# Attention of a two-layer kernel: row sums and contexts on 64x128 row tiles

**Profiler page.** The page is one execution under the profiler, slowest core; times in us unless marked ns, Lnnn a source line. Parts: engine busy times, 40 slices in busy tenths (PEclk is TensorE's granted clock), DMA queues, the critical chain, the costliest instruction groups (busy, mean ns, idle before and its releaser), DMA issues.

```text
span 3525.9 us, 58430 instructions; the slowest of 8 cores (3513.1 to 3525.9 us)
## 1 busy us (share of the span) xinstructions
PE 3207.3 (91%) x22828; PEld 1325.2 (38%) x22828; DVE 2327.4 (66%) x4108; ACT 1972.3 (56%) x2327; POOL 42.1 (1%) x83
## 2 busy tenths in 40 slices
PE   6998979999989999989669889799999899999896
PEld 3333344444443333323333333444444433333233
DVE  5766586544657777767557665965446577777675
ACT  3888652000249999973138886510002599999721
POOL 0000000000000000000000000000000000000000
PEclk9999989999999999999879999899999999999998
DMA  6010015220001110033460010152200011100334
GB/s 155 23 29 26 23 29 96 44 48 1 1 15 23 36 30 23 17 61 72 110 165 26 26 29 20 29 96 44 48 1 1 15 27 31 30 23 20 61 69 126
DMA packets 80200, 153.81 MB, mean 44 GB/s; under 512 B 45330, under 2 KB 45458, under 8 KB 76084
## 3 DMA queue, kind: packets, MB, share of 16 engines
q0 software_dynamic: 10608, 78.80, 13.1%
q1 hardware_dynamic: 69316, 71.28, 6.9%
HBM read 209.94 MB, written 17.30 MB: 64 GB/s over the span
## 4 chain that ended last, share of the span: by engine, by line
PE 70%; DVE 12%; ACT 7%; DMA 7%; issue 3%; SPq 1%; ACTq 0%; DVEq 0%; POOLq 0%
PE ps L948 22%; PE ps L676 14%; PE ps L816 11%; PE ps L767 11%; ACT pool L1245 4%; PE ps L794 3%; PE ps L1038 2%; DMA z<-pool 2%; PE ps L665 2%; PE ps L674 2%; DMA pool<-row_sums 1%; DMA row_sums<-z 1%; DMA pool<-w_l1o 1%; DMA xres<-x 1%; ACT pool L1284 1%
## 5 line engine op out<-in xcount | busy, mean ns | idle before, releaser
L1245 ACT ACTIVATE pool<-ps,negc 128x1024 bf16<-128x1024 f32 (+3 forms) x1664 | 1671.0, 1073 | 232.8 <-PE ps L767 173.7
L948 PE MATMUL ps<-pool 128*128 128x512 bf16 x4096 | 905.4, 381 | 12.1 <-DVE xres L1699 12.1
L676 PE MATMUL ps<-pool 128*64 128x512 bf16 (+1 forms) x5992 | 754.4, 340 | 18.2 <-DMA pool<-w_l1o 12.6
L1523 DVE TENSOR_TENSOR pool<-pool 128x1024 bf16<-128x1024 bf16 x960 | 655.6, 685 | 81.7 <-ACT pool L1245 50.2
L767 PE MATMUL ps<-pool 64*128 64x512 bf16 (+3 forms) x3328 | 632.8, 377 | 55.5 <-ACT pool L1245 42.9
L816 PE MATMUL ps<-pool 128*64 128x512 bf16 (+3 forms) x3328 | 657.0, 391 | 2.2 <-DVE pool L1531 1.8
L1699 DVE SCALAR_TENSOR_TENSOR xres<-ps,w,xres 128x512 f32<-128x512 f32 x512 | 378.8, 750 | 386.0 <-PE ps L948 385.9
L948 PEld LDWEIGHTS ps<-pool 128*128 128x128 bf16 x4096 | 396.5, 98 | 500.8 <-issue 22.7
L676 PEld LDWEIGHTS ps<-pool 128*64 128x64 bf16 x5992 | 331.3, 110 | 204.9 <-issue 41.5
L1182 ACT ACTIVATE lnv<-mv,cst 128x2 f32<-128x2 f32 x48 | 14.4, 300 | 693.6 <-DVE mv L1388 693.6
L767 PEld LDWEIGHTS ps<-pool 64*128 64x128 bf16 x3328 | 159.5, 93 | 622.6 <-ACT pool L1245 342.6
(11 more groups left out here) (186 smaller groups left out, 2073.9 us busy)
## 6 DMA issues: line engine op xcount, KB each, us to landing
pool<-row_sums SPq DMA_DIRECT2D x256, 128.0 KB, 2.9
pool<-w_exp POOLq DMA_DIRECT2D x16, 2048.0 KB, 16.3
xres<-x SPq DMA_DIRECT2D x16, 1024.0 KB, 9.3
out<-xres SPq DMA_DIRECT2D x16, 1024.0 KB, 8.9
pool<-w_l1qk POOLq DMA_DIRECT2D x16, 512.0 KB, 6.4
pool<-w_l0o POOLq DMA_DIRECT2D x2, 2048.0 KB, 15.6
z<-pool SPq DMA_DIRECT2D x256, 2.0 KB, 1.8
pool<-w_l1v POOLq DMA_DIRECT2D x8, 512.0 KB, 6.2
```

The costliest lines, as they stand in the source:

```text
L676: ins = pe.go(pe.e.matmul(out[64 * h:64 * h + 64], lhsT[:, 64 * h:64 * h + 64], rhs, start=start, stop=stop, tile_position=(0, 64 * h)))
L948: ins = pe.go(pe.e.matmul(self.bank(b), self.pl(P1 + c * 2048 + t * 128, 128), self.pl(self.EXPERT_AT[ex] + c * 1024 + nh * 512, 512), sta ...
L1245: ac.go(ac.e.activation(at[:, :, c0:512], src, AF.Exp, bias=self.negc[:, hp % 2:hp % 2 + 1], scale=1.0)).then_inc(self.t_ex[L].sem)
L1523: dv.go(dv.e.tensor_tensor(acc, first, tile, ALU.add)).then_inc(self.t_ad[L].sem)
```

**Old kernel.**

| | before |
|---|---|
| time, median of 3 runs | 3522.03 us (3520.48 to 3523.35) |
| profiled execution, span of the slowest core | 3525.9 us |
| spans of all cores | 3513.1 to 3525.9 us |
| TensorE matmul busy | 3207.3 us (91%), 22828 matmuls |
| TensorE weight load busy | 1325.2 us (38%) |
| VectorE busy | 2327.4 us (66%) |
| ScalarE busy | 1972.3 us (56%) |
| exponentials, L1245 | 1671.0 us, 1664 of them |
| VectorE tile additions, L1523 | 655.6 us, 960 of them |
| scores, L767 | 632.8 us, 3328 of them |
| contexts, L816 | 657.0 us, 3328 of them |
| row sums, L794 | 247.4 us, 1408 of them |

**Task.**

```python
# layer 0: causal attention, 16 heads of 64, inner width 256
c_q = x @ W_dq;  c_kv = x @ W_dkv
Q, K, V = c_q @ W_uq, c_kv @ W_uk, c_kv @ W_uv
scores = einsum('bqhd,bkhd->bhqk', Q, K) / sqrt(64)   # masked to the lower triangle
out = einsum('bhqk,bkhd->bqhd', softmax(scores), V) @ W_o

# layer 1: attention over all keys, 16 heads of 64
q, k, v = split(xn @ W_qkv.T + b_qkv)
out = einsum('bhqk,bhkd->bhqd', softmax(q @ k.T / 8), v) @ W_out.T + b_out
```

**Change tried.** The values get a layout of 192 columns per head pair and key tile: 64 of the first head, 64 ones, 64 of the second head. One head's stationary operand is then 128 columns wide, its own values and the ones, and gives the context on one half of the PSUM partitions and the row sum on the other; each head has a bank of its own (4 and 5). A context matmul covers 64 of the 128 keys, so a slot has four of them, in two parts; the two heads run at once on opposite row halves, and the second part swaps the halves. A step of one parity does one part of two slots. The contexts of a new block open four steps after the last slot of the block before. Matmuls for sums and VectorE's additions are gone, and one copy of two banks replaces the copies of contexts and sums. Fillers go as pairs of groups, one on each row half, that swap halves midway, with a semaphore at the swap; where they stand in a step is planned anew. Buffers move (P3 grows by 4096 columns; the last two key-value buffers lie apart), GpSimd writes the ones, and the scratch for dynamic DMA descriptors is set to 8192.

```diff
-P0, P1, P2, P3, P4, P5, P6, P_END = (0, 16384, 32768, 40960, 53248, 59392,
-                                     63488, 67584)
+P0, P1, P2, P3, P4, P5, P6, P_END = (0, 16384, 32768, 40960, 57344, 63488,
+                                     67584, 71680)
 WOUT_SPLIT = 6
 LAG = 1
-SUM_LAG = 3
 RING = 6
+VT = 384
...
+    def units(self, pair):
+        kind = pair[0][0]
+        if kind in ("nk", "nb"):
+            return [(pair, 0, True, 0, 3.0 if kind == "nk" else 0.5)]
+        m = self.mm[kind]
+        n = 4 * m if kind == "v" else 2 * m
+        return [(pair, j, j == n - 1, self.part(kind, m, j),
+                 0.5 if kind == "v" else 1.0) for j in range(n)]
+    @staticmethod
+    def part(kind, m, j):
+        return (j // m) % 2 if kind != "v" or j < 2 * m else 1 - (j // m) % 2
...
+    def contexts(self):
+        self.ctx = [[] for _ in range(self.n_steps)]
+        self.begins, self.group_of = set(), {}
+        wanted = [[j for j in range(self.n)] for _ in range(2)]
+        block_end = {}
+        opened = {(0, 0): 0}
+        for (hp, qb), e in self.last.items():
+            opened[(hp, qb + 1) if qb < 3 else (hp + 1, 0)] = e + 4
+        for i in range(1, self.n_steps + 2):
+            at = min(i, self.n_steps - 1)
+            todo = wanted[i % 2]
+            while todo and todo[0] < i and i >= opened[self.slots[todo[0]][0:2]]:
+                j = todo.pop(0)
+                block = self.slots[j][0:2]
+                if block not in block_end:
+                    self.begins.add((j, i % 2))
+                block_end[block] = (j, i % 2)
+                self.ctx[at].append((j, i % 2))
+        assert not wanted[0] and not wanted[1]
...
+            cc = self.cc(L, g)
+            sums = (cc[64:65, 0:512], cc[0:1, 512:1024])
             rows = self.rows_d[g % 2]
-            sp.wait_ge(self.t_zc[L], s, g)
+            sp.wait_ge(self.t_ce[L], s, g)
             for h in range(2):
-                sp.dma(z8[64 * h:64 * h + 64], zc[64 * h:64 * h + 1], self.d_zr[L])
+                sp.dma(z8[64 * h:64 * h + 64], sums[h], self.d_zr[L])
...
+    def pool_ones(self, po, buf):
+        at = self.vbuf(buf)
+        po.go(po.e.memset(
+            self.pl(at, NT * VT).rearrange("p (t n) -> p t n", n=VT // 2)[
+                :, :, 64:128], 1.0)).then_inc(self.s_ones.sem)
...
-    def pe_halves(self, pe, out, lhsT, rhs, start, stop, wide):
-        if wide:
-            return pe.go(pe.e.matmul(out, lhsT, rhs, start=start, stop=stop))
-        for h in range(2):
-            ins = pe.go(pe.e.matmul(
-                out[64 * h:64 * h + 64], lhsT[:, 64 * h:64 * h + 64], rhs,
-                start=start, stop=stop, tile_position=(0, 64 * h)))
-        return ins
...
+        turn = self.plan[L].turn_no.get((pair[0], j))
+        if turn is not None:
+            pe.wait_ge(self.t_turn[L], s, turn)
+        m = WOUT_SPLIT if kind == "w" else 2 if L == 0 else 8
+        h = j // (2 * m)
+        for k, g in enumerate(pair):
+            half = part if k == 0 else 1 - part
+            lhsT, rhs = self.fill_operands(L, g, j % m, h, 64 * half, 64 * half + 64)
+            out = self.bank(6 + self.plan[L].groups[g] % 2,
+                            256 if kind == "v" else 512, 256 * h)
+            ins = pe.go(pe.e.matmul(out, lhsT, rhs, start=j % (2 * m) == 0,
+                                    stop=j % (2 * m) == 2 * m - 1,
+                                    tile_position=(64 * half, 0)))
+            if end:
+                ins.then_inc(self.t_fl[L].sem)
+        if (pair[0], j + 1) in self.plan[L].turn_no:
+            ins.then_inc(self.t_turn[L].sem)
...
-    def pe_sums(self, pe, s, L, g, src, c0, start, stop):
-        if start:
-            if g:
-                pe.wait_ge(self.t_zc[L], s, g - 1)
-            elif L == 0:
-                pe.wait_ge(self.f_add, s - 1, 31)
-            else:
-                pe.wait_ge(self.u_ev, s, 7)
-        w = 512 - c0
-        for h in range(2):
-            ins = pe.go(pe.e.matmul(
-                self.bank(5, w, c0, 64 * h, 64 * h + 64), self.ones[:, 0:64],
-                src[:, h * 512 + c0:h * 512 + 512], start=start, stop=stop,
-                tile_position=(0, 64 * h)))
-        return ins
-    def pe_contexts(self, pe, s, L, i):
+    def pe_contexts(self, pe, s, L, run):
         plan = self.plan[L]
-        hp, qb, kt, nkt, r, c0 = plan.slots[i]
-        at = self.exps(L, i)
-        w = 512 - c0
-        pair, g = hp // 2, hp * 4 + qb
-        pe.wait_ge(self.t_fe[L], s, plan.groups[("v", pair, kt - kt % 2)])
-        if kt == 0:
-            if g:
-                pe.wait_ge(self.t_ce[L], s, g - 1)
-            elif L == 0:
-                pe.wait_ge(self.f_add, s - 1, 31)
-            else:
-                pe.wait_ge(self.u_ev, s, 7)
-        pe.wait_ge(self.t_ex[L], s, i)
-        for h in range(2):
-            ins = pe.go(pe.e.matmul(
-                self.bank(4, w, c0, 64 * h, 64 * h + 64),
-                self.pl(self.vbuf(pair) + kt * 256 + (hp % 2) * 128 + h * 64, 64),
-                self.pl(at + h * 512 + c0, w), start=kt == 0, stop=kt == nkt - 1,
-                tile_position=(0, 64 * h)))
-        if r >= 0:
-            ins = self.pe_sums(pe, s, L, g, self.pl(at, 1024), c0, kt == 0,
-                               kt == nkt - 1)
+        for i, part in run:
+            hp, qb, kt, nkt, r, c0 = plan.slots[i]
+            at = self.exps(L, i)
+            w = 512 - c0
+            pair, g = hp // 2, hp * 4 + qb
+            pe.wait_ge(self.s_ones, s, 2 * L + pair % 2)
+            pe.wait_ge(self.t_fe[L], s, plan.groups[("v", pair, kt - kt % 2)])
+            if (i, part) in plan.begins:
+                if g:
+                    pe.wait_ge(self.t_ce[L], s, g - 1)
+                elif L == 0:
+                    pe.wait_ge(self.f_add, s - 1, 31)
+                else:
+                    pe.wait_ge(self.u_ev, s, 7)
+            pe.wait_ge(self.t_ex[L], s, i)
+            for h in range(2):
+                q = (part + h) % 2
+                ins = pe.go(pe.e.matmul(
+                    self.bank(4 + h, w, c0),
+                    self.pl(self.vbuf(pair) + kt * VT + (hp % 2) * 192 + h * 64, 128,
+                            64 * q, 64 * q + 64),
+                    self.pl(at + h * 512 + c0, w, 64 * q, 64 * q + 64),
+                    start=(i, part) in plan.begins, stop=(i, part) in plan.ends,
+                    tile_position=(64 * q, 0)))
         ins.then_inc(self.t_cx[L].sem)
-    def pe_run_sums(self, pe, s, L, i):
-        plan = self.plan[L]
-        for r, j in plan.sums_at[i]:
-            hp, qb, kt, nkt = plan.slots[j][0:4]
-            pe.wait_ge(self.t_ad[L], s, plan.adds[j])
-            self.pe_sums(pe, s, L, hp * 4 + qb, self.acc(L, r), 0,
-                         kt == plan.run - 1, kt == nkt - 1
-                         ).then_inc(self.t_sm[L].sem)
     def pe_attention(self, pe, s, L):
         plan = self.plan[L]
-        for u in plan.init:
-            if L == 1 and u[0:2] == (("k", 0, 3), 0):
+        for g in plan.init:
+            if L == 1 and g == ("k", 0, 3):
                 self.pe_l1_transposes(pe, s, 7)
-            self.pe_fill(pe, s, L, u, True)
+            self.pe_fill_whole(pe, s, L, g)
         self.pe_scores(pe, s, L, 0)
-        for i in range(plan.n + LAG):
-            for u in plan.pre[i]:
-                self.pe_fill(pe, s, L, u)
+        n_run = 0
+        for i in range(plan.n_steps):
             if i + 1 < plan.n:
                 self.pe_scores(pe, s, L, i + 1)
-            begins = i >= LAG and plan.slots[i - LAG][2] == 0
-            if not begins and i >= LAG:
-                self.pe_contexts(pe, s, L, i - LAG)
-            self.pe_run_sums(pe, s, L, i)
-            for u in plan.post[i]:
+            for u in plan.fills[i][:plan.ahead[i]]:
                 self.pe_fill(pe, s, L, u)
-            if begins:
-                self.pe_contexts(pe, s, L, i - LAG)
-        for i in range(plan.n + LAG, plan.n + 8):
-            self.pe_run_sums(pe, s, L, i)
-        for u in plan.flush:
-            self.pe_fill(pe, s, L, u, True)
+            for run in plan.ctx[i]:
+                if n_run:
+                    pe.wait_ge(self.t_cx[L], s, n_run - 1)
+                self.pe_contexts(pe, s, L, run)
+                n_run += 1
+            for u in plan.fills[i][plan.ahead[i]:]:
+                self.pe_fill(pe, s, L, u)
...
-                if plan.slots[j][4] < 0:
-                    run = j - plan.slots[j][2] % plan.run + 1
-                    ac.wait_ge(self.t_ad[L], s, plan.adds[max(run, j)])
+                ac.wait_ge(self.t_cx[L], s, plan.group_of[j])
...
+            heads = lambda v: v.rearrange("p (u h n) -> p u h n", u=2, h=2)
+            for j in range(2):
+                dst = self.pl(self.vbuf(pair) + (t + j) * VT, VT).rearrange(
+                    "p (u n) -> p u n", u=2)
```

(165 more changed lines are left out.)

332 lines of the change are left out of this document (148 added, 184 removed).

**After the run.** Change in run time: +3.2%.

| | before | after |
|---|---|---|
| time, median of 5 runs | 3523.35 us | 3649.69 us |
| ratio of after to before | | 1.032 (95% interval 1.0283 to 1.0357) |
| profiled execution, span of the slowest core | 3525.9 us | 3648.2 us |
| spans of cores 4 and 5 in it, mean | 3516.0 us | 3613.7 us |
| TensorE matmul busy, matmuls | 3207.3 us, 22828 | 3169.4 us, 24668 |

The kernel is 3.2% slower. In the profiled execution after, cores 0 to 3 ran at a mean granted clock of 0.936 to 0.945 and took 3632.5 to 3648.2 us; cores 4 and 5 ran at 0.956 and 0.957, against 0.967 before. In another execution after, all cores ran at 0.955 to 0.959 and the kernel took 3622.19 us, still 2.8% longer than before.

What follows compares the result with a forecast made beforehand. The slower of TensorE and ScalarE per tile of scores was taken to bound both attentions. Two sequences, 2 x (12 us in layer 1 + 22 us in layer 0) = 68 us, gave 3455 us, range 3400 to 3522.

Steps and rivals of the forecast that it cites:

- the price of switches: Both attentions: each switch between row and column tiles costs about 0.1 us, 0.2 us a layer-1 step; the change removes both.
- the doubled context work: Both attentions: contexts now take 128 output columns, which adds one matmul pair of 0.21 us per full tile.
- the net per full tile of layer 1: Layer 1's attention: switches and sums saved, less the added context pair, leave TensorE only 0.04 us less per full tile.
- at most 3% of some 560 us can go: I take 12 us per sequence, with the block ends: Layer 1's attention: ScalarE is busy 96.67 of 100 us, which caps the gain; 12 us saved per sequence.
- 22 us per sequence in layer 0: Layer 0's attention: of 45 us of TensorE time saved, 22 us show, as TensorE often waits for ScalarE.
- the 45 us of TensorE time per sequence: Layer 0's attention: 192 full and 128 diagonal tiles save 19 + 26 = 45 us of TensorE time.
- The way to the other side: Accumulations wait on swapped row halves, contexts on their banks' copy: 0.06 us a step over 1,664 steps, near 3550 us; slower 0.15.

**Why the prediction was wrong.**

The forecast was 3455 us, 68 us faster; the kernel got 3.2% slower, 3649.69 us against 3523.35. On the two cores with the highest clock it is 97.7 us slower, and both attentions of layer 1 account for 98 of them (588.6 to 637.6 us each).

- **Right: the price of switches and that they would go.** It read about 0.1 us for a switch between row and column tiles. In one attention of layer 1 the weight loads ahead of scores and contexts had stood 217 us with no releaser, and after the change the largest such group is 25.8 us, 15.0 of it one wait for weights. With the fillers alone put back on column tiles, a switch again cost 0.53 - 0.43 = 0.10 us. The Trainium skill, TensorEngine Tiling (Array Packing), Key Properties, says that changing the tiling mode drains TensorE; the trace agrees that a switch costs time, with 0.32 us from one pair to the next across a switch and 0.21 us without.
- **Right: the doubled context work.** One part of the contexts of two slots takes 0.43 us, two pairs of 0.21. With fillers on column tiles and contexts on row tiles a head pair of layer 1 takes 78.1 us against 70.4 before: the context half of the change alone costs layer 1 some 50 us per attention, and the filler half pays 37 us of it back once VectorE is in order. That the net per full tile of layer 1 would be only 0.04 us better was about sound: a step with two filler pairs takes 1.08 us after, against 1.09 before. That left no room for new waits.
- **Wrong, and the step that failed: "at most 3% of some 560 us can go: I take 12 us per sequence, with the block ends".** That step took ScalarE's 97% busy time as the room and TensorE's sum as the only other term, and left out what new waits the plan puts in front of TensorE; instead of 12 us less, layer 1's attention took 49 us more. The reading of 3% was off as well: exponentials that follow each other come every 1.00 us, so 64 of them could take 64 us where a head pair took 70.4, and with half the context columns left out one took 68.7 at full clock. It was not the room that was missing. Three new waits were found in layer 1. First, the copy of the two context banks stood on VectorE behind two readouts, two squares and two scalings, and TensorE stood 1.75 us at such an opening; with the copy put first, the attention took 10.6 us less. With half the context columns left out and the copy where it was, TensorE stood the same 1.75 us, so that wait is no debt of its own work. Second, the output projection's fillers started in the first slots of the last head pair and waited 14.75 us for weights, against 6.34 before; with them held back to slot 18, it took 16.2 us less, of which some 8 came back after it. Both together took 36.3 of the 49 us away, more than their sum, as with the copy alone the wait for weights had grown to 18.1 us; some 8 us came back behind each attention, and the whole kernel got 64 us shorter on those cores (40 in an execution in which their clock was 0.01 lower). Third, a filler pair holds both filler banks until VectorE has read both: 22.6 us of waits for that readout per attention stay, and one more readout of 0.75 us per pair made the kernel 53.9 us longer, 64% of the 84 us added, so it is mostly on the path. The remaining 12.7 us against before (15.8 more in head pairs 1 to 6, 3.3 more in head pair 0, 6.4 less in head pair 7) were not taken away by a run; this third wait is their likeliest cause, not a shown one. One interval of 2.2 us or more per head pair stays, where fillers stand 1.26 us for the readout.
- **Wrong: 22 us per sequence in layer 0.** Its attention did become 9.3 us shorter, but the stretch behind it 15.9 us longer. The last head pair fell from 66.5 to 53.6 us because the new plan leaves 12 groups of the output projection for the end, 72 matmuls of 0.21 us, where 17 matmuls were left before; that is time moved. The seven head pairs ahead of it went from 295.8 to 299.3 us. The clock, which the forecast put at nothing, has a part in that: on these cores TensorE spent 12 us per sequence of them at 1.2 GHz before and 30 after, while it was busy less (265 of 293 us before, 242 of 295 after, on one core). Those of the fourth to seventh head pair that ran at full clock throughout, on any core, took 41.4 to 43.0 us before and 40.3 to 40.9 after, so at full clock layer 0 did gain. A microsecond at the lower level cost some 0.4 us, an estimate from head pairs with and without such stretches, so these 18 us more at that level cost some 7 us. The readouts are on the path too (9.3 us more with one readout added per pair). With the copy put first and late fillers in layer 1 the seven took 296.4 us, and 293.6 with single fillers on column tiles on top of that, with 23 and 13 us at the lower clock. How the 45 us of TensorE time per sequence divide beyond that, and why the clock fell more often, stays open.
- **The way to the other side had half of it.** It named contexts piling up behind the copy of their two banks, with 3550 us, and row halves waiting for each other. The first was there, as two long intervals per head pair rather than 0.06 us a step. The second was small: 7.1 us of waits of contexts for contexts in layer 0 and no such row among the larger waits of layer 1. It got a chance of 0.15, and waits for the readout of filler pairs and for weights were not thought of.

The main cause of the slowdown is thus new waits of TensorE in layer 1's attention: with the copy of contexts put first and the projection's fillers held back, 64 of the 98 us by which the kernel was longer go, and 3.6 of the 4.3 us that a head pair (1 to 5) lost lay in the two long intervals at block openings. The Trainium skill, TensorEngine Tiling (Array Packing), Gotcha 1: PSUM Pressure, says that row tiling increases the pressure on PSUM, since row tiles write to different banks; the trace agrees, with 34.5 us of waits of fillers for the readout of their banks per attention, where before, with one filler bank filled while the other was emptied, the largest such group was 4.2 us. The 17.8 us of waits for the copy of contexts came from its place in VectorE's order and went down to 4.5 with it.

**What to carry to other kernels.**

When a change takes work from one engine and makes the pieces on another larger and fewer, write down the order of the engine that frees the buffers: what stands ahead of each release, and how long. A pair that fills both of two buffers is no longer double-buffered, however little work it is. And when a stage is within a few per cent of another engine's pace, its price is not its busy sum but every step that exceeds that pace; steps without work don't pay back. Here 27 of 64 steps stood at the pace of 1.00 us and 37 above it.

**What the runs showed of the hardware.**

- VectorE's scaling took 0.683 us on 64 partitions x 512 and 0.685 us on 128 x 512 before: splitting an operation by partitions doubled its price (256 of them, 174.7 us).
- A copy of two PSUM banks, 128x1024 f32, took 1.22 us, against 0.69 + 0.69 us for two of one bank.
- With half the context columns left out, TensorE's mean granted clock on cores 4 and 5 was 0.938, against 0.956 and 0.957 with all of them, in the profiled executions. Head pairs of layer 1 that ran at 1.00 throughout took 68.7 us, the others 71.4. The records don't tell why the clock fell.
